# Seven block products instead of eight for a pair of batches, in a gated cross-attention kernel

## The edit

Two batches with halves (A0, A1) and (B0, B1) times the blocks (W_mem^T, Wa) of two rows are a 2x2 by 2x2 block product. The kernel before makes it with eight block products; the changed one makes it with seven (`pair_p1` to `pair_p7`), with sums of the halves of A (`sum_pair`) and of the weights (`combine_weights`, once) as operands. Partial sums are shared: ScalarE copies a bank to another one, on which TensorE goes on adding (`seed_beta`, `seed_delta`), and VectorE takes a fifth product out of a bank of its own and adds it to the gate (`bias_on_p5`, `bias_on_u4`, `add_pair`). This is done for batches 2 and 3 of the first group, for both pairs of groups 1 to 6, and for batches 0 and 1 of the last group, where the products of batch 2 stand between those of the pair, in two banks of their own (`early_gate`, `early_ctx`) and with a third row buffer. The last batch is unchanged. The softmax is released by pair, and the stores of the blocks to be swapped come ahead of the store of batch 0. The helpers that only gained a bank or row argument, and the first group's own order, are left out of the diff.

```diff
--- before.py
+++ after.py
@@ -66,6 +66,7 @@
...
+        s_hi, s_lo = sb("s_hi", [P, 2, 4, S], F32R), sb("s_lo", [P, 2, 4, S], F32R)
...
-        row = sb("row", [P, 2, D])
+        s_sum = sb("s_sum", [P, 2, 4, S])
+        e_bias, e_sum = sb("e_bias", [P, D]), sb("e_sum", [P, D])
+        row = sb("row", [P, 3, D])
...
+        tc, tc_hi, tc_lo = wx_raw, wc_hi, wc_lo
...
+        ps_alpha, ps_beta, ps_gamma, ps_delta, ps_eps = ps_ctx[0], ps_gate[1], ps_gate[0], ps_ctx[1], ps[0]
+        early_gate, early_ctx = ps[2], ps[3]
...
         wa_made = sem("wa_made")
@@ -201,11 +212,9 @@
                     else:
                         sp.wait_ge(xt_lo_done, GB * (g + 1))
                     load_xt(g + 3, 1 - p)
-                if first:
+                if left > 1:
                     swap_blocks(g + 1)
                 store(g, 0)
-                if left > 1 and not first:
-                    swap_blocks(g + 1)
...
@@ -305,49 +313,90 @@
...
-            def square(g, b):
+            def split_a_pair(g, j):
+                b, n = 2 * j, GB * g + 2 * j
+                act.wait_ge(a_made, n + 1)
+                hi(a_hi[:, b], a_of(b)).then_inc(a_hi_done, 1)
+                act.wait_ge(sum_done, 4 * (2 * g + j) - 3)
+                hi(a_hi[:, b + 1, 1], ps_a[b + 1][:, S:2 * S]).then_inc(a_hi_done, 1)
+
+            def split_sums(g, j):
+                act.wait_ge(sum_done, 4 * (2 * g + j))
+                hi(s_hi[:, j], s_sum[:, j]).then_inc(s_hi_done, 1)
+
+            def seed_beta(g, j):
+                act.wait_ge(p1_made, 2 * g + j)
+                act.wait_ge(z_done, GB * g + 2 * j)
+                act.copy(ps_beta[:, :], ps_alpha[:, :]).then_inc(seed1_done, 1)
+
+            def seed_delta(g, j):
+                act.wait_ge(u3_made, 2 * g + j)
+                act.wait_ge(u_done, GB * g + 2 * j)
+                act.copy(ps_delta[:, :], ps_beta[:, :]).then_inc(seed2_done, 1)
+
...
-            def slots(g, p, loads=None, second=False, last=False, split=True):
-
-
-                if not (second or last):
-                    split_xt(g + 1, 1 - p, GB - 1, loads[0])
-                split_a(g)
+                act.activation(row[:, at], row[:, at], ACT.Tanh, scale=0.5).then_inc(tanh_done, 1)
+
+            def slots(g, p, loads=None, split=True):
+
+
+                split_a_pair(g, 0)
+                split_sums(g, 0)
+                split_a_pair(g, 1)
                 square(g - 1, GB - 1)
-                if not last:
-                    keep_q(g + 1)
+                keep_q(g + 1)
+                split_sums(g, 1)
+                seed_beta(g, 0)
+                softmax_pair(g + 1, 0)
+                seed_delta(g, 0)
+                softmax_pair(g + 1, 1)
+                tanh(g, 0)
+                if split:
+                    split_xt(g + 2, p, 0, loads)
+                square(g, 0)
+                seed_beta(g, 1)
+                tanh(g, 1)
+                if split:
+                    split_xt(g + 2, p, 1, loads)
+                seed_delta(g, 1)
+                square(g, 1)
+                tanh(g, 2)
+                if split:
+                    split_xt(g + 2, p, 2, loads)
+                square(g, 2)
+                if split:
+                    split_xt(g + 2, p, 3, loads)
+                tanh(g, 3)
+
+            def last_slots(g):
+
+                split_a_pair(g, 0)
+                split_a(g, (2, 3))
+                split_sums(g, 0)
+                seed_beta(g, 0)
+                square(g - 1, GB - 1)
+                seed_delta(g, 0)
                 tanh(g, 0)
                 square(g, 0)
-                if split:
-                    split_xt(g + 2, p, 0, loads[1])
-
-                if not last:
-                    softmax(g + 1)
                 tanh(g, 1)
-                if split:
-                    split_xt(g + 2, p, 1, loads[1])
+                tanh(g, 2, 2)
                 square(g, 1)
-                tanh(g, 2)
-
-                if split:
-                    split_xt(g + 2, p, 2, loads[1])
-                square(g, 2)
-                if not last:
-                    tanh(g, 3)
+                square(g, 2, 2)
...
@@ -493,34 +551,97 @@
...
+            def sum_pair(g, j):
+
+                b, n, done = 2 * j, GB * g + 2 * j, 4 * (2 * g + j) - 4
+                dve.wait_ge(a_made, n + 2)
+                dve.tensor_reduce(s_sum[:, j, 0], ps_a[b + 1][:, 0:2 * S].rearrange("p (k s) -> p s k", k=EC), AX.X,
+                                  ALU.add).then_inc(sum_done, 1)
+                dve.wait_ge(a_hi_done, n + 1)
+                dve.wait_ge(sum_done, done + 1)
+                dve.tensor_tensor(s_sum[:, j, 1], s_sum[:, j, 0], ps_a[b][:, 0:S], ALU.subtract).then_inc(sum_done, 1)
+                dve.wait_ge(sum_done, done + 2)
+                dve.tensor_tensor(s_sum[:, j, 3], ps_a[b][:, S:2 * S], s_sum[:, j, 1], ALU.subtract).then_inc(sum_done, 1)
+                lo(a_lo[:, b], a_of(b), a_hi[:, b]).then_inc(a_lo_done, 1)
+                dve.wait_ge(a_hi_done, n + 2)
+                dve.tensor_tensor(s_sum[:, j, 2], ps_a[b + 1][:, S:2 * S], s_sum[:, j, 1],
+                                  ALU.subtract).then_inc(sum_done, 1)
+                lo(a_lo[:, b + 1, 1], ps_a[b + 1][:, S:2 * S], a_hi[:, b + 1, 1]).then_inc(a_lo_done, 1)
+
+            def split_sums(g, j):
+                dve.wait_ge(s_hi_done, 2 * g + j)
+                lo(s_lo[:, j], s_sum[:, j], s_hi[:, j]).then_inc(s_lo_done, 1)
+
+            def bias_on_p5(g, j):
+
+                dve.wait_ge(z_done, GB * g + 2 * j)
+                dve.wait_ge(p5_made, 2 * g + j)
+                dve.tensor_tensor(e_bias[:, :], ps_eps[:, :], bias[:, :], ALU.add).then_inc(e_bias_done, 1)
+
+            def bias_on_u4(g, j):
+
+                dve.wait_ge(e_bias_done, 2 * g + j)
+                dve.wait_ge(u2_made, 2 * g + j)
+                dve.tensor_tensor(e_sum[:, :], ps_beta[:, :], e_bias[:, :], ALU.add).then_inc(e_sum_done, 1)
+
+            def add_pair(g, b):
+
+                dve.wait_ge(out_done, GB * g + b - 1)
+                dve.wait_ge(e_sum_done, 2 * g + b // 2)
+                dve.wait_ge(gate_made, GB * g + b + 1)
+                other = e_bias if b % 2 else e_sum
+                dve.tensor_tensor(row[:, b % 2], ps_gate[b % 2][:, :], other[:, :], ALU.add).then_inc(z_done, 1)
+
+            def combine_weights(n):
+
+                if n == 0:
+                    dve.wait_ge(ld_wt, 16)
+                    dve.wait_ge(wx_lo_done, DC)
+                    dve.tensor_tensor(tc[:, 0, :], ps_ctx[0][:, :], wt_raw[:, 0, :], ALU.subtract).then_inc(tc_done, 1)
+                elif n == 1:
+                    dve.wait_ge(tc_done, 1)
+                    dve.tensor_tensor(tc[:, 1, :], ps_ctx[1][:, :], tc[:, 0, :], ALU.subtract).then_inc(tc_done, 1)
+                elif n == 2:
+                    dve.wait_ge(tc_done, 2)
+                    dve.tensor_tensor(tc[:, 2, :], tc[:, 1, :], wt_raw[:, 0, :], ALU.subtract).then_inc(tc_done, 1)
+                else:
+                    dve.tensor_tensor(tc[:, 3, :], wt_raw[:, 1, :], tc[:, 1, :], ALU.subtract).then_inc(tc_done, 1)
+
+            def split_combined(h):
+                pair = slice(2 * h, 2 * h + 2)
+                dve.wait_ge(tc_hi_done, h + 1)
+                lo(tc_lo[:, pair, :], tc[:, pair, :], tc_hi[:, pair, :]).then_inc(tc_lo_done, 1)
+
...
@@ -555,74 +676,106 @@
...
-
-            def slots(g, p, loads, before, second=False, last=False, split=True):
-
-
-                if not last:
-                    split_xt(g + 1, 1 - p, GB - 1)
-                for b in range(GB):
-                    split_a(g, b)
-                    if b == 0:
-                        fuse(g - 1, GB - 1, 1 - p, before)
+                add_pair(0, 3)
+
+            def slots(g, p, loads, before, second=False, split=True):
+
+
+                split_xt(g + 1, 1 - p, GB - 1)
+                sum_pair(g, 0)
+                weigh(g - 1, GB - 1)
+                split_sums(g, 0)
+                fuse(g - 1, GB - 1, 1 - p, before)
+                sum_pair(g, 1)
+                split_sums(g, 1)
                 finish(g - 1, GB - 2, stores=not second)
+                keep_q(g + 1)
                 finish(g - 1, GB - 1, stores=not second)
-                if not last:
-                    keep_q(g + 1)
-                add_bias(g, 0)
+                bias_on_p5(g, 0)
+                softmax_bias(g + 1, 0)
+                bias_on_u4(g, 0)
+                softmax_bias(g + 1, 1)
+                add_pair(g, 0)
+                normalise(g + 1)
                 weigh(g, 0)
                 fuse(g, 0, p, loads)
-                if not last:
-                    softmax_bias(g + 1)
+                transpose_blocks(g + 1)
+                add_pair(g, 1)
+                bias_on_p5(g, 1)
                 if split:
                     split_xt(g + 2, p, 0)
-                finish(g, 0)
-                if not last:
```

(257 more changed lines are left out.)

79 lines of the change are left out of this document (51 added, 28 removed).

## The program it belongs to

```python
memory_proj = jnp.einsum('bme,de->bmd', memory, W_mem)
scores = jnp.einsum('bnd,bmd->bnm', hidden_states, memory_proj) / jnp.sqrt(jnp.float32(D))
attn = jax.nn.softmax(scores, axis=-1)
memory_context = jnp.einsum('bnm,bmd->bnd', attn, memory_proj)
gate_input = jnp.concatenate([hidden_states, memory_context], axis=-1)
gate = jax.nn.sigmoid(jnp.einsum('bnf,df->bnd', gate_input, W_gate) + b_gate)
fused = hidden_states + gate * memory_context
return _rmsnorm(fused, norm_w)
```

## Where the time went without the edit

| | before |
|---|---|
| median of 3 runs | 265.89 us (265.69 to 266.24) |
| profiled execution, its time | 265.71 us |
| its span | 263.9 us |
| TensorE matmuls busy | 257.5 us (98%), 1276 instructions |
| VectorE busy | 155.1 us (59%), 278 instructions |
| ScalarE busy | 97.4 us (37%), 251 instructions |
| GpSimd busy | 29.2 us (11%) |
| chain that ended last | TensorE 95%, issue 2%, VectorE 1%, ScalarE 1% |
| granted TensorE clock | 0.996 of full speed |

### Its profile

One profiled execution on the slowest core, in us unless ns is written; L12 is line 12 of the kernel. 1 busy time (PEld: TensorE's weight loads), 2 busy tenths in 40 slices (PEclk: granted clock), 3 DMA queues, 4 the chain that ended last, 5 costly groups with the idle time before them and its releaser, 6 DMA issues.

```text
span 263.9 us, 3707 instructions
## 1 busy us (share of the span) xinstructions
PE 257.5 (98%) x1276; PEld 216.6 (82%) x1276; DVE 155.1 (59%) x278; ACT 97.4 (37%) x251; POOL 29.2 (11%) x71
## 2 busy tenths in 40 slices
PE   8999999999999999999999999999999999999991
PEld 4888888888888888888888888888888888888891
DVE  3787387727657285654856267581856537454464
ACT  4685244604324043431535043240434314242222
POOL 1000011111111011110111110110111101111211
PEclk9999999999999999999999999999999999999998
DMA  7999903583243814157231832435141532112112
GB/s 237 405 393 374 404 17 106 160 304 151 101 140 106 343 68 131 71 179 302 79 119 49 305 163 106 132 107 210 40 148 52 170 151 79 40 42 79 40 42 81
DMA packets 15998, 41.08 MB, mean 156 GB/s; under 512 B 1776, under 2 KB 5616, under 8 KB 14064
## 3 DMA queue, kind: packets, MB, share of 16 engines
q1 hardware_dynamic: 15840, 40.77, 42.2%
q10 hardware_dynamic: 144, 0.13, 0.1%
HBM read 30.67 MB, written 10.22 MB: 155 GB/s over the span
## 4 chain that ended last, share of the span: by engine, by line
PE 95%; issue 2%; DVE 1%; ACT 1%; POOL 0%; POOLq 0%; DVEq 0%
PE ps_gate L662 16%; PE ps_gate L664 16%; PE ps_gate L663 16%; PE ps_ctx L662 6%; PE ps_ctx L664 6%; PE ps_ctx L663 6%; PE ps L743 5%; PE ps L722 5%; PE ps L662 5%; PE ps L664 5%; PE ps L663 5%; PE ps_gate L816 1%; PE ps L694 1%; PE ps L697 1%; PE ps L700 1%
## 5 line engine op out<-in xcount | busy, mean ns | idle before, releaser
L322 ACT ACTIVATE row<-row 128x512 f32<-128x512 f32 x31 | 19.6, 632 | 88.7 <-DVE row L501 88.5
L662 PE MATMUL ps_gate<-wx_hi,xt_hi 128*128 128x512 f32 (+1 forms) x128 | 50.8, 397 | 0.0
L664 PE MATMUL ps_gate<-wx_hi,xt_lo 128*128 128x512 f32 (+1 forms) x128 | 49.5, 387 | 0.0
L663 PE MATMUL ps_gate<-wx_lo,xt_hi 128*128 128x512 f32 (+1 forms) x128 | 49.4, 386 | 0.0
L501 DVE TENSOR_TENSOR row<-ps_gate,bias 128x512 f32<-128x512 f32 x31 | 21.4, 690 | 32.2 <-PE ps_gate L664 32.0
L508 DVE SCALAR_TENSOR_TENSOR row<-row,ps_ctx 128x512 f32<-128x512 f32 x31 | 21.3, 688 | 21.6 <-ACT row L322 21.6
L265 POOL TENSOR_TENSOR safe_sq<-mean_sq,eps 128x1 f32<-128x1 f32 x31 | 8.2, 264 | 224.0 <-ACT squares L316 224.0
L316 ACT ACTIVATE squares<-row 128x512 bf16<-128x512 f32 x31 | 19.6, 631 | 30.8 <-DVE row L515 30.8
L664 PEld LDWEIGHTS ps_gate<-wx_hi,xt_lo 128*128 128x128 f32 x128 | 24.0, 188 | 5.1
L663 PEld LDWEIGHTS ps_gate<-wx_lo,xt_hi 128*128 128x128 f32 x128 | 24.1, 188 | 4.5
L662 PEld LDWEIGHTS ps_gate<-wx_hi,xt_hi 128*128 128x128 f32 x128 | 24.1, 188 | 4.4
(11 more groups left out here) (102 smaller groups left out, 393.9 us busy)
## 6 DMA issues: line engine op xcount, KB each, us to landing
x_rows<-x_dram SPq DMA_DIRECT2D x8, 1024.0 KB, 5.3
out_dram<-result SPq DMA_DIRECT2D x31, 256.0 KB, 2.0
xt_raw<-x_t_dram SPq DMA_DIRECT2D x7, 1024.0 KB, 7.8
mt<-mem_t_dram SPq DMA_DIRECT2D x8, 512.0 KB, 3.6
m<-mem_dram SPq DMA_DIRECT2D x8, 512.0 KB, 3.4
blocks_dram<-spare SPq DMA_DIRECT2D x7, 256.0 KB, 2.0
spare<-blocks_dram SPq DMA_DIRECT2D x28, 64.0 KB, 2.0
x_rows<-head_dram SPq DMA_DIRECT2D x4, 384.0 KB, 4.9
```

The lines of the kernel that those rows point to most:

```text
L322: act.activation(row[:, b % 2], row[:, b % 2], ACT.Tanh, scale=0.5).then_inc(tanh_done, 1)
L662: pe.matmul(dst, left[0], right[0], start=first, stop=False)
L663: pe.matmul(dst, left[0], right[1], start=False, stop=False)
L664: return pe.matmul(dst, left[1], right[0], start=False, stop=end)
```

## Measured

The edit saved 3.2% of the run time.

The changed kernel took 257.62 us (median of 4 runs, 257.12 to 257.85) against 265.94 us (265.69 to 266.24): the ratio is 0.9684, 95% interval 0.9666 to 0.9702, so 8.3 us less. The prediction was 257.2 us.

The account below looks back on a forecast made before the run. The prediction took TensorE to bound the kernel: 265.9 - 9.5 for removed matmuls + 1.0 for waits = 257.4 us, rounded down to 257.2. It gave 8 times in 10 between 255.8 and 261.0 us.

Parts of the forecast that it names:

- 9.5: Whole kernel: one block product of three matmuls taken from each of 14 pairs, 14 x 0.68 = 9.5 us saved.
- TensorE bounds, and a product is worth 0.68 us in every pair: Wherever the change acts: TensorE busy 31.00 of 31.00 us, so each removed product of three matmuls saves 0.68 us.
- VectorE and ScalarE absorb what is added: Per group: VectorE gains some 6 us, to about 24 of 29.6 (80%), ScalarE rises to about 14; both stay under TensorE.
- The low part of the first A comes within some tenths of the query product's start: Head of a group: this operand is ready within some tenths of a us of the query product's start; 0.1 us allowed.
- 1 us for waits, 0.1 in each middle group and 0.3 in the first: Allowance for TensorE's waits: 0.1 us a group, 0.3 for the first, where weights' sums precede x's split; 1 us in all.
- the rounding down to 257.2: Whole kernel: the sum of 257.4 us was lowered to 257.2, as some of the allowed waits may not occur.
- The tail is as before: End of the kernel: the last batch, which sets the tail, is unchanged, so no time is gained or lost there.
- The other side, 1 us of waiting for each pair from the copies between banks: Each pair: product-copy-product chain waits 1 us, more than 0.68 saved, giving 270.4 us; slower than before was given 0.06.

## Looking back

### Why the prediction was right

The main cause: 42 matmuls of TensorE, the engine that bounds the kernel, are gone. The time fell from 265.94 to 257.62 us, 8.3 us. With one product of three matmuls made twice in each of the 14 pairs, and all else as changed, the kernel took 267.03 us: the products alone are worth 9.4 us, 0.67 each. The new order of the work and the sums and copies on the other engines together give nothing, as that kernel is 1.0 us slower than the one before with the same number of matmuls. Of the 1.2 us that the gain falls short of 9.5, 0.6 are one wait of TensorE, in the second group, for a PSUM bank that VectorE frees late, 0.2 are the end, and 0.3 small delays in the other middle groups.

- **TensorE bounds, and a product is worth 0.68 us in every pair.** Right. Three matmuls take 0.68 us, from start to start, before and after. The first and the last group each lost 0.68 us up to their last matmul. A group in the middle, which has two pairs, went from 30.83 to about 29.5 us, 1.3 of 1.36. The Trainium skill, "TensorE: Matmul & The Clock Gate", section "Back-to-back issue gap", gives two figures for 512 columns, 216 ns for a single matmul and 131 ns sustained. By the second, 42 matmuls would be worth 5.5 us, as an estimate from that page. The traces show 227 ns a matmul, and the run with the products put back confirms them, so the measurement decides.
- **VectorE and ScalarE absorb what is added.** Right. VectorE was put at about 24 us a group, 80%, and ScalarE at 14; measured were 23.50 and 13.65 of 29.50 us. One more 128x512 addition of VectorE in each of six groups, where it waited for TensorE, left the time at 257.94 us, 0.3 above the changed kernel's and within the scatter. For ScalarE no run was made; behind the start the trace has no wait of TensorE for it. The Trainium skill, "Perfetto Trace Analysis", section "Identifying Performance Opportunities", says that a kernel is generally improved by improving its most-contended engine. This case agrees: that engine is TensorE here, and the time fell by 8.3 us while VectorE's busy time rose by 42.
- **The low part of the first A comes within some tenths of the query product's start.** Right in time, and the narrowest place. The same addition put ahead of the sums of the first pair cost 4.2 us (3.7 in the trace of the groups, six times 0.61), with a wait of TensorE for that low part in each of the six groups. In the changed kernel's group 3 it is ready at 111.62 us, and the query product starts at 111.79. The prediction spoke of an operand, but the query product doesn't read A: it writes to the PSUM bank that holds the first A, and has to wait until VectorE has read it out.
- **1 us for waits, 0.1 in each middle group and 0.3 in the first.** The sum was about right, its parts were not, and that they add up is luck. The first group lost none: the sums of the weights fitted in. But its order made VectorE about 0.5 us late for the group behind it, group 1, which took 30.08 us where 29.47 was due. The whole 0.6 us is lost around one wait, of which the profile counts 0.36 as idle. With VectorE's split of x moved into its idle time that wait went away and group 1 took 29.63; the kernel's time, 257.13 against 257.31 us, didn't separate. The other five middle groups lost 0.3 us together, where 0.1 each was allowed. The sum gave 257.4 us; the rounding down to 257.2, in case some waits didn't occur, went the wrong way.
- **The tail is as before.** This step missed by 0.2 us. Up to the last matmul nothing changed, but the third batch, whose products now stand between those of the pair, is finished later in relation to the last batch: its finishing (248.75 to 249.42 us) holds up the addition for the last half. With the last group put back to eight products the stretch behind the last matmul's start was 5.84 us, against 6.04. Leaving out the eighth product still pays there: 0.69 us less 0.20.
- **The other side, 1 us of waiting for each pair from the copies between banks.** It didn't occur. TensorE has no wait for such a copy or for a fifth product in the whole trace; the chain from product to copy to product fits in the products that stand between its steps. The closest of the four copies in group 3 ends at 129.53 us, 0.44 ahead of the matmul that adds onto it:

```profile
128.96 0.57 ACT L335 COPY ps_gate<-ps_ctx 128x512 f32<-128x512 f32 x1 [0.54 <-DVE row L600]
129.97 0.39 PE L825 MATMUL ps_gate<-wc_hi,s_hi 128*128 128x512 f32 x1
```

From the parts: 9.5 - 0.9 (groups 1 to 6) - 0.2 (the end) = 8.4 us, beside 8.3 measured. Of the 0.3 us of the five later groups about 0.12 stand in group 6, at the start of its query product, where the steps of TensorE are 0.28 and 0.31 us instead of 0.24 and 0.23. That is the place of the same bank again, with a delay too short to count as idle time; that the bank is what delays it isn't shown. The rest, at most 0.06 us a group, stays open.

### What to carry to other kernels

Where one engine is busy all the time, fewer instructions on it, bought with sums and copies on the others, pay at the full distance between two of its starts, even if the others rise by a quarter (VectorE from 155 to 197 us here). Judge the bought work by where it stands and not by the engine's load: one addition of 0.61 us cost next to nothing in an idle stretch (0.2 us in the trace for all six groups) and 0.6 us a group ahead of the reading that frees a bank which TensorE is about to write. A list of waits that is empty doesn't yet mean that nothing is lost: compare the distances of starts with those of an undisturbed group. After such a change look again at the seams: the end of the first group's own order, and the tail, where another engine may have become the one that ends last.

### What was not expected of the hardware

The 28 copies of ScalarE from one PSUM bank to another took 570 ns each on average, beside a TensorE that was busy nearly all the time, and TensorE added onto the copied values at its usual step of 0.23 us. The groups of ScalarE's instructions:

```profile
L335 ACT COPY ps_gate<-ps_ctx 128x512 f32<-128x512 f32 x14 | 8.0, 570 | 17.1 <-PE ps_ctx L821 13.9 <-DVE row L600 3.2
L340 ACT COPY ps_ctx<-ps_gate 128x512 f32<-128x512 f32 x14 | 8.0, 570 | 33.1 <-PE ps_gate L827 33.1
```

A wait cost TensorE more than the idle time that the profile counts: around the idle 0.36 us in group 1, the last matmul before it and the second behind it start 1.07 us apart (51.96 and 53.03), where the same two in group 3 start 0.47 us apart (111.55 and 112.02), so 0.6 us more. Some 0.16 of the other 0.24 us is the overlap of two matmuls that was lost (a duration of 0.40 us against a step of 0.24), and 0.08 the longer step behind the wait (0.31 against 0.23).
